# Attention weights turned by VectorE in 32x32 blocks and moved by DMA, instead of turned by TensorE

### Which function is being tuned?

```python
# layer 0, per batch: C = 256 channels, CI = 128, N = 512
g, phi = g_w @ ctx + g_b, phi_w @ ctx + phi_b
theta  = theta_w @ x + theta_b
y      = ((theta.T @ phi) / N @ g.T).T
x1     = batch_norm(w_w @ y + w_b) + x
# layer 1: D = 32
q, k, v = Wq @ x1 + bq, Wk @ ctx + bk, Wv @ ctx + bv
P       = softmax(q.T @ k, axis=1)        # 512 x 512
out     = v @ P.T + x1
```

### What does the change do?

TensorE's transposes of `probs` go, except in the last slot. The softmax of a batch stays in its four PSUM banks (exponentials and normalising write in place). VectorE turns each bank in 32x32 blocks into SBUF (`turn`), and sixteen DMAs per batch exchange the quadrants between partitions (`move_quadrants`). ScalarE takes the high part of the moved tile from SBUF, GpSimd the low part, in the slot behind; `attend` in slot b works on batch b - 1, and `x1`, `v_h` and `v_l` get three buffers, `pt_h`, `pt_l` and `phig` two. The casts of x and ctx to their high parts go from VectorE to ScalarE. The loop body now has six slots.

```diff
+        QUADS, BLOCK = P // D, D
+        turned = sb("turned", [P, QUADS, NT, NT, BLOCK])
+        pt_raw = [sb(f"pt_raw{p}", [P, QUADS, NT, NT * BLOCK]) for p in range(2)]
+        pt_h = [sb(f"pt_h{p}", [P, NT, N], F32R) for p in range(2)]
+        pt_l = [sb(f"pt_l{p}", [P, NT, N], F32R) for p in range(2)]
+
+        LAST = (B - 1) % 2
+        probs = pt_raw[LAST][:].rearrange("p q i n -> p (q i n)").rearrange("p (j n) -> p j n", j=NT)
+
+        def raw_tile(b, i):
+            return pt_raw[b.parity][:, :, i, :]
+
+        def tile_rows(b, columns, j):
+
+            if is_slot(b, B - 1):
+                return columns[:, j * P:(j + 1) * P]
+            return columns.rearrange("p (q j n) -> p q j n", q=QUADS, j=NT)[:, :, j, :]
...
+            def move_quadrants(b):
+                sp.wait_ge(turned_done, count(b, NT, NT))
+                if is_at_least(b, 2):
+                    sp.wait_ge(pth_saved, count(b.plus(-2), NT, NT))
+                    sp.wait_ge(ptl_saved, count(b.plus(-2), NT, NT))
+                for q in range(QUADS):
+                    for m in range(QUADS):
+                        sp.dma_start(pt_raw[b.parity][m * BLOCK:(m + 1) * BLOCK, q],
+                                     turned[q * BLOCK:(q + 1) * BLOCK, m].rearrange("p i j n -> p i (j n)")
+                                     ).then_inc(pt_moved[b.parity], 16)
...
+                    move_quadrants(b)
+                    if is_at_most(b, B - 3):
                         spread_k(b.plus(2))
+                    if is_at_least(b, 1):
+                        store(b.plus(-1))
...
+            def save_pt_low(d):
+                for i in range(NT):
+                    pool.wait_ge(pth_saved, count(d, NT, i + 1))
+                    nc.gpsimd.tensor_tensor(pt_l[d.parity][:, i, :].rearrange("p (q n) -> p q n", q=QUADS), raw_tile(d, i),
+                                            pt_h[d.parity][:, i, :].bitcast(F32).rearrange("p (q n) -> p q n", q=QUADS),
+                                            ALU.subtract).then_inc(ptl_saved, 1)
+
+            def slot(b):
+                if is_at_least(b, 1):
+                    save_pt_low(b.plus(-1))
...
+            def split_x_high(a):
+                act.wait_ge(x_loaded[a.parity], (a.pair() + 1) * 16)
+                act.wait_ge(theta_ready, count(a.plus(-1), 1, 1))
+                nc.scalar.copy(x_h[:], x_sb[a.parity][:]).then_inc(x_h_done, 1)
...
+            def save_pt_high(d, i):
+                if i == 0:
+                    act.wait_ge(pt_moved[d.parity], (d.pair() + 1) * (16 * QUADS * QUADS))
+                nc.scalar.copy(pt_h[d.parity][:, i, :].rearrange("p (q n) -> p q n", q=QUADS),
+                               raw_tile(d, i)).then_inc(pth_saved, 1)
...
+                else:
                     exponential(b, 0)
                     exponential(b, 1)
                     save_v_high(a, 0)
                     exponential(b, 2)
                     exponential(b, 3)
                     save_v_high(a, 1)
+                    save_pt_high(d, 0)
+                    save_v_high(a, 2)
                     normalise(b, 2)
+                    save_pt_high(d, 1)
+                    save_v_high(a, 3)
                     normalise(b, 3)
+                    save_pt_high(d, 2)
                     save_theta_high(a)
+                    save_pt_high(d, 3)
                     save_mt(a)
                     save_t1_high(a)
+                    if is_at_most(b, B - 3):
+                        split_high(b.plus(2))
+                        split_x_high(b.plus(2))
                     save_q(a)
+                    if is_at_most(b, B - 3):
                         save_k(a.plus(1))
...
+                home = probs[:, j, :] if is_slot(b, B - 1) else s_ps[j][:]
+                nc.vector.tensor_scalar(home, home, rowinv[:, j:j + 1], None, ALU.mult).then_inc(probs_done_dve, 1)
+
+            def turn(b, j):
+
+                dve.wait_ge((probs_done_dve, probs_done_act)[j // 2], count(b, 2, j % 2 + 1))
+                if j == 0 and is_at_least(b, 1):
+                    dve.wait_ge(pt_moved[b.plus(-1).parity], (b.plus(-1).pair() + 1) * (16 * QUADS * QUADS))
+                nc.vector.transpose(turned[:, :, :, j, :].rearrange("p m i n -> p i m n"),
+                                    s_ps[j][:].rearrange("p (i m n) -> p i m n", i=NT, m=QUADS)).then_inc(turned_done, 1)
...
+                else:
+                    for j in range(NT):
+                        row_max(b, j)
+                    save_pgv(a, 0)
+                    row_inverse(b, 0)
+                    normalise(b, 0)
+                    normalise(b, 1)
+                    save_pgv(a, 1)
+                    row_inverse(b, 1)
+                    turn(b, 0)
+                    save_pgv(a, 2)
+                    turn(b, 1)
+                    save_pgv(a, 3)
+                    save_theta_low(a)
+                    turn(b, 2)
+                    turn(b, 3)
+                    save_t1_low(a)
+                    save_out(d, 0)
+                    for c in range(CK):
+                        save_x1(a, c)
+                    save_out(d, 1)
...
-                    pe.wait_ge(ptl_saved, count(a.plus(-1), NT, NT))
+                    pe.wait_ge(turned_done, count(a.plus(-1), NT, 3))
...
+                    if is_at_least(b, 1):
+                        pe.wait_ge(turned_done, count(b.plus(-1), NT, j + 1))
...
-            def transpose_probs(b):
-
-                pe.wait_ge(probs_done_dve, count(b, 2, 2))
-                pe.wait_ge(probs_done_act, count(b, 2, 2))
-                for i in range(NT):
-                    for j in range(NT):
-                        done = nc.tensor.transpose(s_ps[i][:, j * P:(j + 1) * P], probs[:, j, i * P:(i + 1) * P], ident)
-                    done.then_inc(pt_ready, 1)
...
-            def finish(a, b):
-
-                attend(b, 0, range(0, 4))
-                product_t1(a)
-                attend(b, 0, range(4, 9))
-                product_wy(a, 0)
-                product_wy(a, 1)
-                attend(b, 0, range(9, 3 * NT))
-                attend(b, 1, range(0, 1))
-                project_k(a.plus(1))
-                project_q(a)
-                attend(b, 1, range(1, 3 * NT))
...
+                elif is_slot(b, 0):
                     scores(b)
                     project_pgv(a, 0)
                     project_pgv(a, 1)
                     project_theta(a)
                     product_mt(a)
+                    project_pgv(a.plus(1), 2)
+                    product_t1(a)
+                    project_pgv(a.plus(1), 3)
+                    product_wy(a, 0)
+                    product_wy(a, 1)
+                    project_k(a.plus(1))
+                    project_q(a)
+                elif is_slot(b, B - 1):
                     scores(b)
+                    attend(d, 0, range(3 * NT))
+                    attend(d, 1, range(0, 6))
                     transpose_probs_half(b, 0)
+                    attend(d, 1, range(6, 3 * NT))
                     attend_half(b, 0, 0)
                     transpose_probs_half(b, 1)
                     attend_half(b, 0, 1)
                     attend_half(b, 1, 0)
                     attend_half(b, 1, 1)
+                else:
+                    scores(b)
+                    for j in sorted(pgv_order(a)[-2:]) if is_early(a) else range(NT):
+                        project_pgv(a, j)
+                    project_theta(a)
+                    attend(d, 0, range(0, 4))
+                    product_mt(a)
+                    attend(d, 0, range(4, 7))
+                    product_t1(a)
+                    attend(d, 0, range(7, 3 * NT))
+                    product_wy(a, 0)
+                    product_wy(a, 1)
+                    attend(d, 1, range(0, 1))
+                    if is_at_most(b, B - 3):
+                        project_k(a.plus(1))
+                    attend(d, 1, range(1, 5))
+                    project_q(a)
+                    attend(d, 1, range(5, 3 * NT))
```

More of the change, by code:

```diff
@@ L36, with pair, parity, third @@
 COLS = 143
-class Batch(namedtuple("Batch", "pair parity")):
+class Batch(namedtuple("Batch", "group offset")):
+    PERIOD = 6
     def number(self):
-        return self.pair * 2 + self.parity
+        return self.group * self.PERIOD + self.offset
     def plus(self, n):
-        both = self.parity + n
-        return Batch(self.pair + both // 2, both % 2)
+        return Batch(self.group, self.offset + n)
+    def pair(self):
+        return self.group * (self.PERIOD // 2) + self.offset // 2
+    @property
+    def parity(self):
+        return self.offset % 2
+    @property
+    def third(self):
+        return self.offset % 3
 def count(batch, per_batch, done):
@@ L59, in xattn_kernel @@
     PG = 2 * CI
-    assert CI == P and N == 512 and PG + C == 512 and GROUPS == NT and B % 2 == 0 and CK == 2
```

(208 more changed lines are left out.)

154 lines of the change are left out of this document (61 added, 93 removed).

### What does the profiler show before the change?

How to read it: one execution, slowest core, us unless ns; L and a number is a source line. 1 busy time by engine, 2 the same in 40 slices (tenths; PEclk the granted TensorE clock), 3 DMA queues, 4 the chain that set the end, 5 groups by cost and what they waited for, 6 DMA issues and landing times.

```text
span 324.5 us, 5912 instructions
## 1 busy us (share of the span) xinstructions
PE 318.3 (98%) x2053; PEld 246.3 (76%) x2053; DVE 227.8 (70%) x464; ACT 171.2 (53%) x429; POOL 74.7 (23%) x35
## 2 busy tenths in 40 slices
PE   7999999999999999999999999999999999999996
PEld 4767687786877878687786877878688786877756
DVE  4778576676758867577676758867577676758673
ACT  5677283644726366283644726366283644826461
POOL 0520504114050220504114050220504114050000
PEclk9999999999999999999999999999999999999999
DMA  7314240503215051140503305051140503301011
GB/s 252 137 42 138 68 153 33 187 0 115 105 41 180 0 171 47 58 160 32 186 0 97 121 34 184 0 157 61 56 162 32 186 0 95 123 32 58 3 66 65
DMA packets 16795, 29.51 MB, mean 91 GB/s; under 512 B 2064, under 2 KB 2832, under 8 KB 16784
## 3 DMA queue, kind: packets, MB, share of 16 engines
q1 hardware_dynamic: 16496, 29.30, 27.2%
q10 hardware_dynamic: 288, 0.07, 0.1%
HBM read 17.83 MB, written 8.39 MB: 81 GB/s over the span
## 4 chain that ended last, share of the span: by engine, by line
PE 93%; DVE 2%; ACT 2%; DMA 2%; SPq 0%; issue 0%
PE pv_ps L857 27%; PE ring_ps L702 25%; PE pv_ps L702 12%; PE s_ps L828 8%; PE s_ps L819 5%; PE ring_ps L780 4%; PE ring_ps L716 2%; PE ring_ps L789 2%; PE s_ps L808 2%; DMA vec<-vectors_dram 1%; PE ring_ps L746 1%; PE pv_ps L874 1%; PE s_ps L874 1%; PE pv_ps L746 1%; DVE negmax L525 1%; DMA k_rep<-k_rep 1%
## 5 line engine op out<-in xcount | busy, mean ns | idle before, releaser
L299 POOL TENSOR_TENSOR ctx_l<-ctx_sb,ctx_h 128x1024 fp32r<-128x1024 f32 x15 | 36.0, 2399 | 194.7 <-DVE ctx_h L469 193.8
L368 ACT ACTIVATE probs<-s_ps,negmax 128x512 f32<-128x512 f32 x64 | 43.7, 695 | 41.2 <-DVE negmax L525 41.2
L857 PE MATMUL pv_ps<-pt_h,v_l 128*128 128x512 f32 x120 | 51.7, 430 | 0.0
L569 DVE SCALAR_TENSOR_TENSOR out_sb<-pv_ps,vec,x 128x512 f32<-128x512 f32 x30 | 22.5, 751 | 37.8 <-PE pv_ps L857 37.8
L857 PE MATMUL pv_ps<-pt_h,v_h 128*128 128x512 f32 x120 | 48.8, 406 | 0.0
L857 PE MATMUL pv_ps<-pt_l,v_h 128*128 128x512 f32 x120 | 47.8, 398 | 0.0
L525 DVE TENSOR_REDUCE negmax<-s_ps 128x1 f32<-128x512 f32 x64 | 39.7, 684 | 6.1 <-PE s_ps L819 6.1
L305 POOL TENSOR_TENSOR x_l<-x_sb,x_h 128x1024 fp32r<-128x1024 f32 x16 | 38.5, 2406 | 22.1 <-DVE x_h L475 22.1
L402 ACT ACTIVATE q_parts<-s_ps,vec 128x128 f32<-128x128 f32 x16 | 5.9, 368 | 62.0 <-PE s_ps L808 62.0
L575 DVE TENSOR_TENSOR pt_l<-s_ps,pt_h 128x512 fp32r<-128x512 f32 x60 | 37.1, 681 | 0.2 <-ACT pt_h L379 0.2
L379 ACT CAST pt_h<-s_ps 128x512 fp32r<-128x512 f32 x60 | 30.6, 602 | 0.2 <-PE s_ps L828 0.2
(11 more groups left out here) (131 smaller groups left out, 583.6 us busy)
## 6 DMA issues: line engine op xcount, KB each, us to landing
x_sb<-x_dram SPq DMA_DIRECT2D x16, 512.0 KB, 4.5
ctx_sb<-ctx_dram SPq DMA_DIRECT2D x15, 512.0 KB, 3.7
out_dram<-out_sb SPq DMA_DIRECT2D x30, 256.0 KB, 2.1
k_rep<-k_rep SPq DMA_DIRECT2D x48, 64.0 KB, 2.0
ctx_sb<-ctx_dram SPq DMA_DIRECT2D x2, 256.0 KB, 3.2
pgv_raw<-w_pgv_dram SPq DMA_DIRECT2D x2, 256.0 KB, 4.0
out_dram<-out_sb SPq DMA_DIRECT2D x4, 128.0 KB, 1.7
pack_b<-w_pack_b_dram SPq DMA_DIRECT2D x1, 256.0 KB, 4.8
```

The source lines that it names most:

```text
L299: nc.gpsimd.tensor_tensor(ctx_l[b.parity][:], ctx_sb[b.parity][:], ctx_h[b.parity][:].bitcast(F32), ALU.subtract).then_inc(ctx_l_done, 1)
L368: nc.scalar.activation(probs[:, j, :], s_ps[j][:], ACT.Exp, bias=negmax[:, j:j + 1], accum_out=rowsum[:, j:j + 1]).then_inc(exp_done, 1)
L569: nc.vector.scalar_tensor_tensor(out_sb[b.parity][:, c, :], pv_ps[c][:], vec[:, COL_BV + c:COL_BV + c + 1], x1[b.parity][:, c, :], ALU.add ...
L857: last = nc.tensor.matmul(pv_ps[c][:], v[p][:, i, c * P:(c + 1) * P], pt[:, i, :], start=(step == 0), stop=(step == 3 * NT - 1))
```

### How long did it take before?

| | |
|---|---|
| median of 3 runs | 327.22 us |
| the profiled execution: time, span | 326.25 us, 324.5 us |
| TensorE matmul busy | 318.3 us, 98% |
| VectorE busy | 227.8 us, 70% |
| ScalarE busy | 171.2 us, 53% |
| GpSimd busy | 74.7 us, 23% |
| DMA queue of SyncE, share of 16 engines | 27.2% |
| share of the chain of waits: TensorE, VectorE, ScalarE, DMA | 93%, 2%, 2%, 2% |

### What was predicted before the run?

The prediction took TensorE to bound the kernel where the change acts. It summed 327.2 - 26.2 (transposes) + 9 (new waiting) + 4 (slot 0) - 2 (last slot) = 312, and predicted 311 us, range 301 to 325 (8 in 10).

### What happened to the run time?

The kernel now needs 0.69% less time.

The changed kernel takes 324.71 us (324.07 to 324.96, four runs) beside 327.08 us for the kernel before in the same series: a ratio of 0.9931, with a 95% interval of 0.9916 to 0.9945. It is faster by 0.7%, 2.4 us, where 16 us were forecast.

The account below looks back on a forecast made before the run.

Parts of the forecast that it names:

- 26.2 us of transposes: On TensorE's chain: the transposes of 15 of 16 batches go, 15 x 1.75 = 26.2 us saved.
- new waiting: In loop slots: turns of the last two banks precede t1 and x1; 0.5 to 1 us each, about 9 in 13 slots.
- the moves' price: Sixteen moves per batch: of the size that landed in 2.0 us, with about half a slot before they are needed.
- the ends: Slot 0, without attention to fill TensorE, loses about 4 us; the last, with attention covering its softmax, gives 2 back.
- the prediction's own sum: Whole kernel: 327.2 - 26.2 + 9 + 4 - 2 = 312 us, beside the 311 us predicted.
- The rival that did not come: VectorE's chain: a block turn of 1.4 us makes slots about 20.5 us, the kernel about 340; slower overall 0.12.

### Why was the prediction wrong?

**The main cause.** The change took 15 x 1.75 = 26.2 us of transposes off TensorE, as forecast, and gave 25.0 us of them back in waits and at a lower clock (by the spans of the two profiled executions), where 11 were forecast. The loop's share of that, 8.2 us, was forecast; the 16.8 us of the two ends were not. There TensorE has nothing else to do while the turned weights of a batch are brought to it, and the way is long: each of the sixteen DMAs of a batch holds SyncE's queue for 0.63 us, 10.0 us a batch, and behind them come the high part on ScalarE, the low part on GpSimd, and only then attention. In the loop, attention one slot behind leaves room for all that. For batch 14, in the tail, nothing is left that TensorE could do meanwhile, and 6.9 us are lost (the tail grew by 10.9 us, 4.1 of them work that moved there). For batch 0 the same happens in part in slot 1, which lost 5.9 us. Doubling the number of batch 14's moves at the same bytes cost 11.3 us; with only four of its sixteen moves (part of that batch's weights then being stale), and ScalarE's high parts ahead of the next batch's exponentials, the kernel took 316.8 us instead of 324.7.

**The loop: right.** The prediction took the sixteen transposes of 1.75 us off a slot of 19.5 us and gave 0.5 to 1 us back in new waiting, 9 us over 13 slots. The slots became 18.44 us long: 1.75 us off, 0.69 back. That the size agrees so well is in part luck, for the place of the wait, VectorE's turns ahead of x1 and q, was named only in part. By the chain, 0.27 of the 0.69 us is the product that uses phi and g: its matmuls took 1.16 us instead of 0.89, and it now waits for VectorE's last low part of v (6.0 us in 13 times over the run, 1.0 us before); the transposes, which no longer stand ahead of it, seem to have covered that wait. Attention took 0.18 us more, q 0.13 (its operand is now read in pieces of 32 columns; that this is the reason was not tested), and k 0.07, behind x1. With twelve of sixteen moves left out through the whole loop the slots kept their length, at a DMA share of 0.36 instead of 0.53, so none of the 0.69 us is the moves.

**The step that failed: the moves' price.** The prediction read from the trace that a DMA of this size lands in 2.0 us, and set that against half a slot. The 2.0 us were right, and beside the point: in this trace landings overlap, issues do not. The sum had no term for the queue. With 16 x 0.63 + 2.0 it would have said 12 us; 11.5 were measured from the first issue to the last landing. The trace of before had the number: DMAs of the same size, those that spread k, were issued in a row, and the chain at the start shows two of them, 0.61 and 0.90 us in the queue:

```profile
17.02 0.61 SPq L257
...
17.67 0.90 SPq L257
```

The Trainium skill, "DMA: Bandwidth & Descriptors", section "Issuing engines are not separate DMA queues", calls the time to initiate a DMA usually small relative to the DMA itself. For a single move that holds, 0.59 us in the queue against 2.0 us to land; for sixteen in a row it does not, 10.0 us of issuing against those 2.0 us.

**The second step that failed: the ends.** The prediction let slot 0 lose 4 us and the last slot win 2 us, on the ground that a whole attention there covers the softmax of batch 15. The first held: up to the scores of batch 1 the kernel lost 4.0 us, counted without the work that moved. The second did not. It looked at whether TensorE had work, and not at when the work's operands would be there. The attention of batch 14 can start only when its weights have been turned, moved and split, and all of that stands behind the last scores: TensorE stood for 5.4 us and then worked at a clock of 0.50 behind GpSimd's low parts. The tail lost 6.9 us instead of winning 2. And slot 1, for which the sum had only the 0.7 us of any slot, lost 5.9. For both ends together 2.7 us of loss were forecast and 16.8 measured: the difference of 14 us is the whole miss. (The 311 us stated are 1 us less than the prediction's own sum, without a reason.)

**Two waits, one behind the other.** With four moves instead of sixteen for batch 14 alone the kernel took 322.0 us, only 2.7 us less, for ScalarE then took two exponentials first. Moving the high parts ahead of them, with all moves kept, left it at 324.6. Both together took 7.9 us off, more than the tail had lost. A chain of several engines is shortened by what its next wait allows.

**The start.** With four moves instead of sixteen for batch 0 the kernel took 322.7 us, 2.0 us less, and slot 1 took 18.1 us instead of 20.9: the same row of issues, exposed there for a part of the 5.9 us.

**The rival that did not come.** The way to a slower kernel was a block turn at twice a plain pass, 1.4 us. It took 0.69 us. The Trainium skill, "VectorE: DVE Perf Modes", section "The three transpose paths", says that VectorE turns only within 32x32 blocks. The kernel uses it so, and the time went into what has to follow the turn, the exchange of the blocks.

**What stays open.** The runs took 7.9 us off in the tail and 2.0 us off at the start, each by itself; some 4 of the 14 us were taken off by none. Slot 1 still lost 3.1 us with four moves, behind which high and low parts still come, and no run takes these apart. The clock of TensorE was at 0.50 in the tail after it had stood for 5.4 us, at 0.52 after 2.9 us with four moves of batch 14 alone, and at 1.00 in the run with both edits, in which it did not stand that long. What of the 7.9 us is the clock and what the earlier operands was not separated. Nor was it tried to issue the moves from two queues.

### What carries over to other kernels?

Price a group of DMAs by their row in the issuing queue as well as by the landing of one: count the issues, take the queue's time for one from a place in the trace where several follow each other, and put the product on the chain wherever no other work covers it. When work is put one step behind to hide a long chain, the loop's gain is multiplied by its trips, but the chain's full length appears at the first and at the last step, where little or nothing is there to hide it; walk through both engine by engine before trusting the sum. When the times of such stages are compared before and after, count first the work that the delay moved from one into another. And when one wait is taken off such a chain, look in program order for what the next engine does first.

### What did the runs show of the hardware?

A DMA between partitions of SBUF held SyncE's queue for 0.63 us whether it carried 64 KB (sixteen in 10.0 us) or 32 KB (32 in 20.15 us). A load of 512 KB from DRAM held the same queue for 0.41 us. VectorE turned a 128x512 bank of PSUM in 32x32 blocks into SBUF in 0.69 us, the same as its row maximum of such a bank (0.68 us). And GpSimd was busy for 150.5 us instead of 74.7 without a longer mean time of VectorE's row maxima (684 ns before and after).
